# Mixing and mixture-of-experts feed-forward in full precision on one core: turns of tokens by VectorE and a trip through DRAM in place of TensorE transposes, and one split pass of four moved from GpSimd to VectorE

### What is the reference?

```python
# mixing: per head of 8 channels, k = v = ctx, q = layernorm(x)
kv  = einsum('bhil,bhjl->bijhl', ctx_, ctx_)
y   = causal_conv(kv, ssm_kernel)            # by fft in the reference
out = einsum('bijhl,bhil->bjhl', y + kv * D, q_)
x   = x + out
# feed-forward on t = layernorm(x), 8192 tokens
top8, w = router(t)                          # groups, bias, normalised weights
routed  = sum over the 8 experts e of w_e * (silu(t @ gate_e) * (t @ up_e)) @ down_e
shared  = (silu(t @ sw_gate) * (t @ sw_up)) @ sw_down
x       = x + routed + shared
```

### What was edited?

In the mixing the last of the four passes that form low parts of the products moves from GpSimd to VectorE, and the lists of the last group but one are written within the last four steps. In the feed-forward both sets of TensorE transposes go. VectorE turns 32x32 blocks; for x, four indirect DMAs fetch quarters of the rows, so that the blocks stand where the contraction wants them; for h, VectorE turns the product, ScalarE's queue stores it to a buffer in DRAM in four pieces and loads it back spread over 128 partitions (`hz`). The weights are laid out on the host in the matching order, with gate and up side by side, and loaded with one DMA a unit. In the sums the down product is added first, then the picks; the stores of the sums move from ScalarE's queue to SyncE's, and the order of GpSimd's gathers and picks is exchanged. The core of the diff:

```diff
-def load_weights(sp, raw, w_ld, gate, up, down, before_unit):
+def load_weights(sp, raw, w_ld, gate_up, down, before_unit):
 
     for q in range(GU):
         before_unit(q)
-        for src, c in ((gate, 0), (up, I)):
-            sp.dma_start(raw[:, 2 * q:2 * q + 2, c:c + I],
-                         src[2 * q * P:(2 * q + 2) * P, :].rearrange("(k p) i -> p k i", p=P))\
-                .then_inc(w_ld[q], 16)
+        sp.dma_start(raw[:, 2 * q:2 * q + 2, :], gate_up[:, 2 * q:2 * q + 2, :]).then_inc(w_ld[q], 16)
     for q in range(DN):
         before_unit(GU + q)
-        sp.dma_start(raw[:, L // P + 2 * q:L // P + 2 * q + 2, :],
-                     down[2 * q * P:(2 * q + 2) * P, :].rearrange("(k p) i -> p k i", p=P))\
+        sp.dma_start(raw[:, KX + 2 * q:KX + 2 * q + 2, :], down[:, 2 * q:2 * q + 2, :])\
             .then_inc(w_ld[GU + q], 16)
 
 
 def expert_weights(A, e):
     one = slice(e, e + 1) if isinstance(e, int) else bass.ds(e, 1)
-    return [A[k][one].rearrange("o a b -> (o a) b") for k in ("w_gate", "w_up", "w_down")]
+    return [A[k][one].rearrange("o p k i -> (o p) k i") for k in ("w_gu", "w_dn")]
...
-                wait(pool, kv_low, GROUPS * n + q - 1)
+                if q == 1:
+                    wait(pool, kv_low_last, n)
+                else:
+                    wait(pool, kv_low, (GROUPS - 1) * n + (0 if q == 0 else q - 1))
...
                 kv_lower(s, 1)
                 pair_products(s, 3)
                 kv_lower(s, 2)
-                kv_lower(s, 3)
-                if s.u < 7 and routes(s, s.u, 2):
+                if isinstance(s.block, int) and s.block == BLOCKS - 1:
+                    list_tokens(s.block - 2, (2 * s.u, 2 * s.u + 1))
+                elif s.u < 7 and routes(s, s.u, 2):
                     list_tokens(s.block - 2, ((0,), (1,), (2,), (3,), (4,), (5,), (6, 7))[s.u])
+                elif routes(s, 7, 2):
+                    free_place(s.block - 2)
...
+            def free_place(r):
+                pool.wait_ge(listed, 16 * RB * K * (r + 1))
+                pool.sem_inc(place_free, 1)
...
-            list_tokens(NTILE // RB - 2, (4, 5, 6, 7))
+            free_place(NTILE // RB - 2)
...
+            def last_kv_lower(s):
+
+                if not s.on(KVS):
+                    return
+                n, i = s.n(KVS), s.slot(KVS)
+                dve.wait_ge(kv_high, GROUPS * (n + 1))
+                dve.tensor_tensor(klo[i][:, 6:8, :], kv[1][:, :, :], khi[i][:, 6:8, :].bitcast(F32), ALU.subtract)\
+                    .then_inc(kv_low_last, 1)
+
...
                     dve.wait_ge(out_mm, n + 1)
                     dve.tensor_tensor(xr[:, :], xr[:, :], ps[:, :], ALU.add).then_inc(out_added, 1)
+                last_kv_lower(s)
...
+            def store_half(n, i):
+                sp.wait_ge(pick_used, K // 2 * (n + 1))
+                sp.dma_start(shd[bass.ds(n * P, P), :], yrow[i][:, :]).then_inc(half_st[i], 16)
+
+            def store_sum(n, i):
+                sp.wait_ge(pick_used, K // 2 * (NTILE + n + 1))
+                sp.dma_start(head_rows(out, n), yrow[i][:, :]).then_inc(out_st[i], 16)
...
             def gather(t, slot, turns):
 
-                wait(pool, xT_mm, t - 1 if not isinstance(t, int) else max(t - 1, 0))
+                wait(pool, x_turned, t - 1 if not isinstance(t, int) else max(t - 1, 0))
                 pool.wait_ge(idx_ld[slot], 16 * (turns + 1))
-                settle(pool, pool_turns)
-                pool.indirect_dma_start(out=xg[slot][:, :], out_offset=None, in_=xnd,
-                                        in_offset=bass.IndirectOffsetOnAxis(ap=idx[slot][:, 0:1], axis=0))\
-                    .then_inc(x_ld[slot], 16)
+                pool.tensor_tensor(xidx[slot][:, :], idx[slot][:, :], quad[:, :], ALU.add).then_inc(xidx_ready, 1)
+                pool.wait_ge(xidx_ready, t + 1)
+                for q in range(QUADS):
+                    settle(pool, pool_turns)
+                    pool.indirect_dma_start(out=xg[slot][:, q, :], out_offset=None, in_=quarters,
+                                            in_offset=bass.IndirectOffsetOnAxis(ap=xidx[slot][:, q:q + 1], axis=0))\
+                        .then_inc(x_ld[slot], 16)
 
...
             def tile(c):
-                if c.part(-1) is not None:
-                    fetch_picks(c.n(-1 - SH0), c.slot(-1 - SH0), c.part(-1))
                 if c.on(3):
                     load_list(c.n(3), c.slot(3), c.half(3))
                 if c.on(2):
                     gather(c.n(2), c.slot(2), c.half(2))
+                if c.part(-1) is not None:
+                    fetch_picks(c.n(-1 - SH0), c.slot(-1 - SH0), c.part(-1))
                 if c.part(-1) is None and c.on(-1):
                     store(c, c.slot(-1))
...
             def x_high(t):
-                act.wait_ge(xT_mm, t + 1)
-                act.activation(xhi[:, :, :].rearrange("p k t -> p (k t)"), xps[:, :], ACT.Copy).then_inc(x_hi, 1)
+                act.wait_ge(x_turned, t + 1)
+                wait(act, gu_mm, t)
+                act.activation(xhi[:, :, :], xt[:, :, :], ACT.Copy).then_inc(x_hi, 1)
+
+            def spread_h(t, slot):
+
+                act.wait_ge(h_turned, t + 1)
+                for q in range(QUADS):
+                    act.dma_start(hsd[slot].rearrange("(b r) q x -> r b q x", r=SQ)[:, :, q, :],
+                                  hb[q * SQ:(q + 1) * SQ, :].rearrange("r (b x) -> r b x", x=P)).then_inc(h_st, 16)
+
+            def collect_h(t, slot):
+                act.wait_ge(h_st, 16 * QUADS * (t + 1))
+                wait(act, h_lo, t)
+                act.dma_start(hz[:, :, :, :].rearrange("p q k s -> p (q k s)"),
+                              hsd[slot].rearrange("p q x -> p (q x)")).then_inc(h_ld, 16)
...
             def tile(c):
                 t = c.n()
-                store_sum(c)
+                if c.on(1):
+                    x_high(c.n(1))
                 if c.on():
                     act.wait_ge(gu_mm, t + 1)
-                    wait(act, hT_mm, t)
+                    wait(act, h_st, 16 * QUADS * t)
                     act.activation(hb[:, :], gps[:, :], ACT.Silu).then_inc(silu_done, 1)
                 if c.on(1):
-                    x_high(c.n(1))
                     if c.part(-1) != 1:
                         with act.If(entry(act, c.n(1), F_FIRST, 1) == 1):
                             split_gu(entry(act, c.n(1), F_EXPERT, NE - 1))
+                if c.on():
+                    spread_h(t, c.slot())
                 if c.on(-1) and c.part(-1) is None:
                     act.wait_ge(down_mm, t)
                     wait(act, y_st[c.slot(-1)], 16 * c.half(-1))
                     act.activation(yrow[c.slot(-1)][:, 0:512], yps[:, 0:512], ACT.Copy).then_inc(y_act, 1)
                 if c.on():
-                    act.wait_ge(hT_mm, t + 1)
-                    act.activation(hhi[:, :, :].rearrange("p k t -> p (k t)"), hps[:, :], ACT.Copy).then_inc(h_hi, 1)
+                    collect_h(t, c.slot())
+                    act.wait_ge(h_ld, 16 * (t + 1))
+                    wait(act, down_mm, t)
+                    act.activation(hhi[:, :, :].rearrange("p k (q s) -> p q k s", s=SQ), hz[:, :, :, :], ACT.Copy)\
+                        .then_inc(h_hi, 1)
                 if c.fixed and t == 0:
                     split_dn(0)
                 elif c.part(-1) != 1:
...
+            def x_turn(t, slot, turns):
+
+                dve.wait_ge(x_ld[slot], 16 * QUADS * (turns + 1))
+                wait(dve, x_lo, t)
+                dve.transpose(xt[:, :, :].rearrange("p k t -> p (k t)"),
+                              xg[slot][:, :, :].rearrange("p q (k r) -> p k q r", r=SQ)).then_inc(x_turned, 1)
+
             def x_low(t):
                 dve.wait_ge(x_hi, t + 1)
-                low(xlo[:, :, :].rearrange("p k t -> p (k t)"), xps[:, :],
-                    xhi[:, :, :].rearrange("p k t -> p (k t)")).then_inc(x_lo, 1)
+                low(xlo[:, :, :], xt[:, :, :], xhi[:, :, :]).then_inc(x_lo, 1)
...
             def tile(c):
                 t = c.n()
+                if c.on(1):
+                    x_low(c.n(1))
                 if c.on():
                     dve.wait_ge(silu_done, t + 1)
-                    dve.tensor_tensor(hb[:, :], hb[:, :], ups[:, :], ALU.mult).then_inc(h_done, 1)
+                    dve.tensor_tensor(hp[:, :], hb[:, :], ups[:, :], ALU.mult).then_inc(h_done, 1)
+                    dve.wait_ge(h_done, t + 1)
+                    dve.transpose(hb[:, :], hp[:, :]).then_inc(h_turned, 1)
                 if c.on(1):
-                    x_low(c.n(1))
                     if c.part(-1) != 1:
                         with dve.If(entry(dve, c.n(1), F_FIRST, 1) == 1):
                             split_gu(entry(dve, c.n(1), F_EXPERT, NE - 1))
+                if c.on(2):
+                    x_turn(c.n(2), c.slot(2), c.half(2))
                 i = c.slot(-1)
                 if c.part(-1) is not None:
```

(166 more changed lines are left out.)

16 lines of the change are left out of this document (6 added, 10 removed).

### Where does the old version spend its time?

One profiled execution on the slowest core, in us unless ns is written; L12 is line 12 of the kernel. 1 busy time (PEld: TensorE's weight loads), 2 busy tenths in 40 slices (PEclk: granted clock), 3 DMA queues, 4 the chain that ended last, 5 costly groups with the idle time before them and its releaser, 6 DMA issues.

```text
span 14567.7 us, 197598 instructions
## 1 busy us (share of the span) xinstructions
PE 14154.1 (97%) x67488; PEld 11758.2 (81%) x67489; DVE 5159.7 (35%) x5698; ACT 3086.2 (21%) x4072; POOL 4261.2 (29%) x4357
## 2 busy tenths in 40 slices
PE   9989993999999999999999999999999999999999
PEld 7878783888888888888888888888888888888887
DVE  6877774122121222122212222313112112455544
ACT  4434441111111122112112222212111111111111
POOL 6778884111111111111111111111111112333333
PEclk9999996999999999999999999999999999999999
DMA  4555553122121232122212222313112112666666
GB/s 127 110 100 113 107 109 62 64 76 75 59 74 61 74 110 91 59 76 91 77 58 93 91 92 105 120 60 122 59 59 74 60 58 98 205 206 205 205 208 200
DMA packets 482743, 1491.03 MB, mean 102 GB/s; under 512 B 87745, under 2 KB 87873, under 8 KB 482450
## 3 DMA queue, kind: packets, MB, share of 16 engines
q0 software_dynamic: 286720, 890.00, 18.3%
q1 hardware_dynamic: 177938, 531.68, 13.4%
q10 hardware_dynamic: 17920, 67.12, 1.1%
HBM read 1083.97 MB, written 421.38 MB: 103 GB/s over the span
## 4 chain that ended last, share of the span: by engine, by line
PE 82%; DMA 0%; DVE 0%; issue 0%; ACT 0%; DVEq 0%; ACTq 0%; SPq 0%; POOLq 0%; POOL 0%
PE gps L1267 25%; PE ups L1267 25%; PE yps L1267 25%; PE xps L1274 4%; PE hps L1307 2%; DVE wlo L1195 0%; DMA raw<-in_L_ffn_w_up_dram 0%; ACT whi L1133 0%; DMA xg<-xnd,idx 0%; DVE yrow L1221 0%; DMA picked<-yd,gidx 0%; ACTq L1015 0%; DVEq L1015 0%; DVE xlo L1195 0%; DVE hlo L1195 0%
## 5 line engine op out<-in xcount | busy, mean ns | idle before, releaser
L1112 POOL DMA_INDIRECT yd<-yrow,yidx x544 | 575.6, 1058 | 7752.7 <-DVE yrow L1245 7752.7
L1231 DVE TENSOR_TENSOR hb<-hb,ups 128x512 f32<-128x512 f32 x672 | 462.1, 688 | 6196.5 <-ACT hb L1152 6196.5
L1267 PE MATMUL gps<-whi,xhi 128*128 128x512 f32 x5376 | 2157.2, 401 | 34.2 <-DVE wlo L1195 30.6
L1267 PE MATMUL ups<-whi,xlo 128*128 128x512 f32 x5376 | 2113.6, 393 | 0.0
L1267 PE MATMUL gps<-wlo,xhi 128*128 128x512 f32 x5376 | 2111.9, 393 | 0.0
L1267 PE MATMUL ups<-whi,xhi 128*128 128x512 f32 x5376 | 2111.3, 393 | 0.0
L1267 PE MATMUL gps<-whi,xlo 128*128 128x512 f32 x5376 | 2111.0, 393 | 0.0
L1267 PE MATMUL ups<-wlo,xhi 128*128 128x512 f32 x5376 | 2093.8, 389 | 0.0
L1152 ACT ACTIVATE hb<-gps 128x512 f32<-128x512 f32 x672 | 402.5, 599 | 6727.6 <-PE ups L1267 6702.7
L1267 PE MATMUL yps<-whi,hhi 128*128 128x512 f32 x5376 | 1726.3, 402 | 4.5 <-DVE hlo L1195 4.5
L1267 PE MATMUL yps<-wlo,hhi 128*128 128x512 f32 x5376 | 1674.2, 393 | 0.0
(11 more groups left out here) (166 smaller groups left out, 17985.3 us busy)
## 6 DMA issues: line engine op xcount, KB each, us to landing
raw<-in_L_ffn_w_gate_dram SPq DMA_DIRECT2D x128, 512.0 KB
raw<-in_L_ffn_w_up_dram SPq DMA_DIRECT2D x128, 512.0 KB
raw<-in_L_ffn_w_down_dram SPq DMA_DIRECT2D x64, 1024.0 KB
kT<-in_ctx_dram SPq DMA_DIRECT2D x64, 704.0 KB, 10.1
xin<-in_x_dram SPq DMA_DIRECT2D x64, 512.0 KB
thi<-kph SPq DMA_DIRECT2D x64, 512.0 KB, 7.0
tlo<-kpl SPq DMA_DIRECT2D x64, 512.0 KB, 8.8
xres<-in_x_dram SPq DMA_DIRECT2D x64, 512.0 KB
```

Source lines behind the costliest of these rows:

```text
L1112: pool.indirect_dma_start(out=yd, in_=yrow[i][:, :], in_offset=None, out_offset=bass.IndirectOffsetOnAxis(ap=yidx[i][:, 0:1], axis=0), bou ...
L1231: dve.tensor_tensor(hb[:, :], hb[:, :], ups[:, :], ALU.mult).then_inc(h_done, 1)
L1267: ins = pe.matmul(ps, rows, w[:, chunk, i * 512:(i + 1) * 512], start=first and n == 0, stop=last_one and n == 2)
```

### How fast was the old version?

| | |
|---|---|
| time, median of 3 | 14531.39 us (14525.39 to 14533.43) |
| profiled execution | 14569.4 us, its span 14567.7 us |
| busy share of the span | PE 97%, PEld 81%, DVE 35%, ACT 21%, POOL 29% |
| PE busy in 0 to 1000 us, 1000 to 2300 us | 941.35 us, 1169.76 us (mixing) |
| PE busy in 2300 to 2700 us | 220.21 us (end of routing, start of the feed-forward) |
| PE busy in 3200 to 6000 us | 2799.99 us (routed experts) |
| PE busy in 12400 to 13400 us, DMA share | 1000.00 us, 0.62 (shared expert) |
| granted TensorE clock in these five stretches | 0.98, 0.95, 0.74, 1.00, 1.00 of 2.4 GHz |

### What was predicted before the run?

TensorE was taken to set the feed-forward's end. From 14531 us: minus 880 (transposes), plus 110 (overruns of the trip of h), plus 5 (four picks at the end), minus 50 (mixing), about 13715 us, range 13560 to 13960.

### Faster or slower?

Run time went down by 4.2%.

The changed kernel takes 13914.63 us (median of four, 13911.73 to 13916.77) against 14529.4 us: a ratio of 0.9577, with a 95% interval of 0.956 to 0.9593. It is 615 us faster; 816 us were forecast.

What follows compares the result with a forecast made beforehand.

Steps and rivals of the forecast that it cites:

- The transposes: Feed-forward: identity turns of x and h leave TensorE, 1.31 us on each of 672 tiles, saving 880 us.
- That step: Feed-forward: without the turns' 1.31 us, a tile falls from 17.82 to 16.51 us if nothing else comes to bind.
- The trip of h through DRAM: Feed-forward: 4.4 us each way; low half of h ready 13.9 us after gate and up, under 16.51 us.
- Overruns: Feed-forward: trip overruns some 2 us at 33 weight splits, perhaps where picks crowd the DMA rings; 110 us charged.
- The mixing: Mixing: one pass of each of 64 heads moves from GpSimd to VectorE; 50 us credited, earlier lists included.
- The strongest case on the other side: Feed-forward: trip takes 8.8 us each way every tile; tile 19.6 us, total 15730 us; slower overall had chance 0.04.

Runs made afterwards that it cites:

- changed, old distances: Changed kernel with an unused 928-byte tile ahead of whi and quad, xidx and hz moved behind picked, restoring the operand distances of the kernel before: 13712.66 us, ratio 0.9441.
- before, shifted: Kernel before with two unused 32-byte tiles, one ahead of whi and one behind wlo: 14709.27 us (one run).

### Why was the prediction right in its direction and 200 us too low in its time?

The forecast was 13715 us, within 13560 to 13960, and faster with a chance of 0.95; the kernel takes 13914.6 us. The main cause of the gain is the one named: the 12 transposes of each of 672 tiles left TensorE, which sets the end of the feed-forward, and that brought 685 us. The sum was wrong in three places: the transposes brought 195 us less than forecast, TensorE's new waits and the slower clock behind them cost some 70 us more than was charged, and the mixing gave 65 to 75 us more. The last two cancel by luck, so the miss is the first.

**The transposes.** The term was 672 x 1.31 = 880 us, on the step that a tile would be 17.82 - 1.31 = 16.51 us. That step failed: it took for granted that the remaining 72 matmuls of a tile keep their spacing. It rose from 229 to 233.3 ns, a tile is 16.80 us, and 672 x 0.29 = 195 us of the 880 were given back: a tile fell by 1.02 us and not by 1.31, and 672 x 1.02 = 685 us. The cause is where the operands lie in SBUF. The change took one tile out of those kept over all stages and added others, and so moved the streamed weights against the loaded parts of x and h. With one unused tile and the new tiles put behind all others, so that the distances were those of before, the changed kernel took 13712.7 us, 202 us less, with a tile of 16.48 us. That this is almost the time forecast is in part the luck of the two other errors. With two unused tiles of 32 bytes in the kernel before, that kernel took 14709.3 us (one run), 180 us more. In neither did the work change.

**The trip of h through DRAM.** The low half of h was forecast 13.9 us after gate and up end; by medians it is ready after 10.9 us in the routed tiles and 13.5 us in those of the shared expert. Overruns were charged with 110 us, 2 us at each of 33 splits of weights and the rest where picks crowd the DMA rings. With the trip left out the kernel took 13808.2 us, 106 us less. The charge was right in size, which is partly luck, as it was wrong in place: not at every split of weights, and little in the crowded tiles of the shared expert, but at ten tiles where the store shared the DMA engines with 6 MB of weights, its small packets one for one with their large ones. Its load was then issued 15.7 to 20.4 us after the turn, and the split of the down weights, behind it in ScalarE's order, came late: TensorE stood up to 15 us. The run without the trip takes its traffic away too, so what that alone costs is not told apart.

**What wasn't in the sum.** At a change of expert gate and up now wait about 1.4 us for the first low part of the weights: with the transposes gone TensorE comes to it sooner, while the splitting takes as long as before (that part is ready 7.3 us after the start of the last matmul of gate and up, 7.0 us before). Waits there sum to 77 us, 31 before; three of them, of 10 to 13 us, stand in both kernels, and 29 short ones are new. After long waits the first matmuls start 0.43 us apart: after the wait of 15 us that ends at 7327 us the granted clock is 0.50 for 4.5 us, the 1.2 GHz level. By the starts in the trace that is some 31 us more than at full spacing, where it was 5 us before.

**The mixing.** 50 us were credited, on the ground that TensorE waited 73 us for VectorE there. About 115 to 125 us came: the first matmul of gate and up starts at 2369.7 us, against 2532.6 in the profile before, whose execution was 38 us over its median, and 2485.6 in another profile of the old mixing. Most of it is a line that the prediction didn't weigh. GpSimd's wait for its own list writes, 91.8 us in six waits before, was moved from right behind the last list to a step later, where they have landed and the trace has no such wait. With that wait alone put back, the kernel took 13988.7 us, 74 us more. The pass moved to VectorE and the lists written earlier share the other 40 to 50 us; that part was not run by itself.

The account: 685 us from the transposes as they came out, less 155 us of new waits and some 26 us of slower clock behind them, is 504 us for the feed-forward; its profiles differ by 490, and the 14 us between are not told apart. With 125 us from the mixing that is the 615 us measured.

The strongest case on the other side, each leg of the trip at 8.8 us on every tile and 19.6 us a tile, didn't come: by medians the two legs took about 6 us of a routed tile (3.2 to the issue of the load, 2.6 from there to the split), hidden behind 16.8 us of TensorE. Its sum was also too kind. It let the trips of two tiles overlap, but ScalarE waits for the load of one tile before it takes up the next, so with both legs at 8.8 us a tile would last an estimated 21 us (1.0 for x, 0.6 for silu, 1.4 for VectorE, 17.6, and 0.6 for the split).

The Trainium skill, "TensorE: Matmul & The Clock Gate", section "Wait — 56ns, not 53.3ns?", gives a warm matmul of 512 columns N / 2.4 GHz and about 2.5 ns, 215.7 ns from start to start. The traces differ: with one load of weights for each matmul no stage here went below 226.7 ns, and 229 and 233.3 ns were measured at the same granted clock, so the spacing had to be read from the trace of the layout in question. For the blocks that VectorE turns, the Trainium skill, "VectorE: DVE Perf Modes", section "The three transpose paths", says that it transposes 32x32 blocks only, never 128x128. The changed kernel is built that way, and no run here tries it otherwise. The 717 and 1259 ns measured here bought the blocks, and the four gathers and the trip through DRAM are the rest of the price.

### What carries over to other kernels?

When work is taken off the engine that sets the end, do not take it for granted that what stays keeps its price: a new layout can give part of the gain back, and here 4 ns on each of 48384 matmuls were 200 us. Where a stream of matmuls fills TensorE, compare the spacing of one stage with that of another (227 in the convolution, 229 in the feed-forward) and try an unused tile between the operands; one of 224 bytes was worth 305 us. A trip through DRAM hidden behind a long product was nearly free here until a burst of loads shared the DMA engines with it; what stands behind it in the same engine's order is what then comes late. And a wait put one step later, where what it waits for has come, was worth 74 us.

### What did the runs show of the hardware that was not expected?

The spacing of 512-column matmuls, each with its own load of weights, depends on the addresses of the streamed and the loaded operand. Distances are those from `whi` to `xhi` (in the convolution from `khi` to `thi`), by the addresses of the built program; spacings are means over the stage, for the convolution the value after the first dozen matmuls of a run of them.

| kernel | distance, bytes | modulo 256 | spacing, ns |
|---|---|---|---|
| convolution, both kernels | 73728 | 0 | 226.7 |
| changed, tile of 224 bytes | 107008 | 0 | 226.7 |
| before | 106688 | 192 | 229.0 |
| changed, old distances | 106688 | 192 | 229.3 |
| before, shifted | 106720 | 224 | 233.1 |
| changed | 106784 | 32 | 233.3 |
| changed, two tiles of 32 bytes | 106816 | 64 | 233.3 |

In the changed kernel the spacing was 233.3 ns with VectorE, ScalarE or GpSimd busy and with each of them idle. That the measure is the distance modulo 256 fits all seven rows and is not shown by them. A modulus of 64 or 128 does not fit: 192 and 64 are the same modulo both, and stand at 229 and 233.3 ns. A wider modulus or the addresses themselves are not ruled out.

The other thing is how a small store fared beside large loads: for 14 us its 576 packets of 0.45 KB in the mean went about one for one with 618 packets of weights of 7.2 KB. That points to the number of its packets, and not to its bytes, as what held it up; a store in fewer, larger pieces was not tried.
